# Four-layer graph network: similarity from divided features, messages multiplied straight from PSUM, small norms left to a further round

## What was changed

- The features are multiplied with their inverse norms once (`unit`), and the similarity of the first round is made from them. In every block the seven operations `scale` (one per chunk: min(rn, cap) times the transposed weights) and the four `y` (one per pair of chunks: sim times scale) become seven `y`, one per chunk: sim times the transposed weights, read from PSUM.
- The cap that max(nr * nc, 1e-8) puts on small norms is applied only in a further round: the number of rounds is raised by one where the least norm is small, and that round starts over with the former operations.
- ORDER and VORDER are new lists.
- The blocks of the preparation and the ordering end without GpSimd's drain. The edge starts are transposed and stored as rows, and read back as rows.
- In the last pass transposes and uses alternate in runs of four instead of two, and the last 28 uses are sorted by output bank, each bank's way back following its uses.

```diff
...
-        block = l.block()
+        block = l.block(no_gpsimd_drain=True)
...
-            sp.wait_ge(s["find"], 8)
-            view = st_dram.rearrange("(j a h y) -> a h y j", j=NJ, a=2, h=2)
-            for a in range(2):
-                for h in range(2):
-                    sp.dma_start(view[a, h], st[SLOTS * a:SLOTS * a + SLOTS, h:2 * NJ:2],
-                                 allow_slow_non_contiguous=True).then_inc(k["starts"], 16)
+            sp.wait_ge(s["wht_act"], len(cuts) + 1)
+            view = st_dram.rearrange("(j a h y) -> h j a y", j=NJ, a=2, h=2)
+            for h in range(2):
+                sp.dma_start(view[h], st_rows[h:2 * NJ:2, :].rearrange("j (a y) -> j a y", a=2)).then_inc(k["starts"], 16)
             sp.wait_ge(s["stored"], 32)
+            sp.wait_ge(k["starts"], 32)
...
+            nc.scalar.activation(st_rows, ps[0:2 * NJ, 0, 0:P], ACT.Copy).then_inc(s["wht_act"], 1)
...
+            nc.tensor.transpose(ps[0:2 * NJ, 0, 0:P], st[:, :], k["ident"][:]).then_inc(s["wht_pe"], 1)
...
-ORDER = [("sims", 0), ("lot", 0), ("turn", 0), ("lot", 1), ("turn", 1), ("lot", 2), ("sims", 1), ("turn", 2), ("lot", 3),
-         ("prop", 0), ("prop", 1), ("lot", 4), ("lot", 5), ("turn", 3), ("sims", 2), ("turn", 4), ("lot", 6), ("prop", 2),
-         ("prop", 3), ("lot", 7), ("turn", 5), ("lot", 8), ("sims", 3), ("turn", 6), ("lot", 9), ("prop", 4), ("prop", 5),
-         ("lot", 10), ("prop", 6)]
-VORDER = [("hi", 1), ("hot", 1), ("scale", 0), ("sim", 0), ("scale", 1), ("hi", 2), ("y", 0), ("hot", 2), ("add", 0),
-          ("scale", 2), ("sim", 1), ("scale", 3), ("hi", 3), ("y", 1), ("hot", 3), ("add", 1),
-          ("scale", 4), ("sim", 2), ("scale", 5), ("hi", 0), ("y", 2), ("scale", 6), ("sim", 3), ("y", 3),
+ORDER = [("sims", 0), ("lot", 0), ("turn", 0), ("lot", 1), ("sims", 1), ("turn", 1), ("lot", 2), ("lot", 3), ("turn", 2),
+         ("prop", 0), ("prop", 1), ("sims", 2), ("turn", 3), ("lot", 4), ("lot", 5), ("lot", 6), ("lot", 7), ("turn", 4),
+         ("prop", 2), ("prop", 3), ("sims", 3), ("turn", 5), ("lot", 8), ("lot", 9), ("lot", 10), ("turn", 6), ("prop", 4),
+         ("prop", 5), ("prop", 6)]
+VORDER = [("sim", 0), ("y", 0), ("hi", 1), ("hot", 1), ("y", 1), ("sim", 1), ("y", 2), ("hi", 2), ("hot", 2), ("add", 0), ("y", 3),
+          ("sim", 2), ("y", 4), ("hi", 3), ("hot", 3), ("add", 1), ("y", 5), ("hi", 0), ("sim", 3), ("y", 6),
           ("hot", 0), ("add", 2), ("add", 3)]
...
-            sp.dma_start(low_st[:], st_dram[0:NP].rearrange("(c p) -> p c", p=P), allow_slow_non_contiguous=True).then_inc(s["deg"], 16)
-            sp.dma_start(deg[:], st_dram[1:NP + 1].rearrange("(c p) -> p c", p=P), allow_slow_non_contiguous=True).then_inc(s["deg"], 16)
+            sp.wait_ge(k["starts"], 32)
+            sp.dma_start(low_row, st_dram[0:NP].rearrange("(c p) -> c p", p=P)).then_inc(s["deg"], 16)
+            sp.dma_start(high_row, st_dram[1:NP + 1].rearrange("(c p) -> c p", p=P)).then_inc(s["deg"], 16)
...
-                c(nc.vector.tensor_reduce(top[:, 0:1], ps[0:1, PR, 0:P], AX.X, ALU.max))
+                c(nc.vector.tensor_reduce(top[:, 3:4], ps[0:1, PR, 2 * P:3 * P], AX.X, ALU.min))
+                c(nc.vector.tensor_tensor(top[:, 4:5], top[:, 3:4], top[:, 3:4], ALU.mult))
+                c(nc.vector.tensor_scalar(tiny, top[:, 4:5], 1.0001e8, None, ALU.is_lt))
+                c(nc.vector.tensor_reduce(top[:, 0:1], ps[0:1, PR, 0:NB], AX.X, ALU.max))
                 c(nc.vector.tensor_scalar(top[:, 1:2], top[:, 0:1], SLOTS / 2 - 0.5, 1.0 / SLOTS, ALU.add, ALU.mult))
                 c(nc.vector.tensor_scalar(top[:, 2:3], top[:, 1:2], MAGIC, -MAGIC, ALU.add, ALU.add))
+                c(nc.vector.tensor_tensor(top[:, 2:3], top[:, 2:3], tiny, ALU.add))
                 nc.vector.tensor_copy(table[0:1, 0:1], top[:, 2:3]).then_inc(s["rounds"], 1)
...
-            def scaling(v, b, i):
-                h0, nh = CHUNKS[i]
-                n, g, lo = P * nh, i // 2, 512 * (i % 2)
-                dve.wait_ge(s["made"], NG * v + (g + 1))
-                dve.wait_ge(s["at"], NC * v + (2 * NC + i + 1))
-                nc.vector.scalar_tensor_tensor(scale[g % 2][:, lo:lo + n], rn_row[:, P * h0:P * h0 + n], cap[:, bass.ds(b, 1)],
-                                               ps[:, AT, 0:n], ALU.min, ALU.mult).then_inc(s["scaled"], 1)
+                nc.vector.tensor_copy(deg[:], ps[:, PR, P:P + NB]).then_inc(s["degs"], 1)
 
             def similar(v, g):
-                dve.wait_ge(s["made"], NG * v + (g + 1))
+                dve.wait_ge(s["scaled"], NC * v + (2 * g - 1 if g >= 2 else g))
                 dve.wait_ge(s["pos"], NG * v + (g + 1))
                 nc.vector.scalar_tensor_tensor(side(sim[g % 2], g), both(g), coef[:, 1:2], side(pos, g),
                                                ALU.mult, ALU.add).then_inc(s["sgn"], 1)
 
-            def weigh(v, g):
-                n = wide(g)
-                dve.wait_ge(s["propped"], NC * v + (2 * NC + (2 * g - 1 if g >= 2 else g)))
+            def weigh(v, b, i):
+                h0, nh = CHUNKS[i]
+                n, g, lo = P * nh, i // 2, 512 * (i % 2)
+                here = slice(lo, lo + n)
+                dve.wait_ge(s["propped"], NC * v + (2 * NC + (i - 2 if i >= 4 else min(i - 1, 1))))
                 dve.wait_ge(s["sgn"], NG * v + (g + 2))
-                dve.wait_ge(s["scaled"], NC * v + (min(2 * g + 2, NC) + 1))
-                nc.vector.tensor_tensor(y[g % 2][:, 0:n], sim[g % 2][:, 0:n], scale[g % 2][:, 0:n], ALU.mult).then_inc(s["made"], 1)
+                dve.wait_ge(s["at"], NC * v + (2 * NC + i + 1))
+                if isinstance(v, int):
+                    nc.vector.tensor_tensor(y[g % 2][:, here], sim[g % 2][:, here], ps[:, AT, 0:n], ALU.mult).then_inc(s["scaled"], 1)
+                else:
+                    dve.wait_ge(s["scaled"], NC * v + (i + 1))
+                    nc.vector.scalar_tensor_tensor(scale[:, 0:n], rn_row[:, P * h0:P * h0 + n], cap[:, bass.ds(b, 1)],
+                                                   ps[:, AT, 0:n], ALU.min, ALU.mult).then_inc(s["made"], 1)
+                    dve.wait_ge(s["made"], NC * (v - NB) + (i + 1))
+                    nc.vector.tensor_tensor(y[g % 2][:, here], sim[g % 2][:, here], scale[:, 0:n], ALU.mult).then_inc(s["scaled"], 1)
...
+                        nc.vector.tensor_tensor(unit[:, 0:NP // 2], whT[:, 0:NP // 2], rn_row[:, 0:NP // 2], ALU.mult)
...
+                    nc.vector.tensor_tensor(unit[:, NP // 2:NP], whT[:, NP // 2:NP], rn_row[:, NP // 2:NP], ALU.mult)
...
+            def restart():
+                c = Chain(dve, s["degs"], 11)
+                dve.wait_ge(s["added"], NG * NB + 1)
+                dve.wait_ge(s["peak"], 2)
+                c(nc.vector.tensor_scalar(kept[:, 1:2], ps[:, PR, 0:1], -1.0, 1.0, ALU.mult, ALU.add))
+                held = k["passed"][:, :, :].rearrange("p g n -> p (g n)")
+                c(nc.vector.tensor_scalar(held, held, kept[:, 1:2], None, ALU.mult))
+                c(nc.vector.scalar_tensor_tensor(st[:], kept[:, 1:2].to_broadcast([P, 2 * NJ]), float(SLOTS), st[:], ALU.mult, ALU.add))
+                c(nc.vector.tensor_scalar(st[:], st[:], -float(SLOTS), None, ALU.add))
...
-                    ins = mm(ps[:, SIM + i % 2, 0:P * nh], wh_b[par][rows, :], whT[rows, P * h0:P * (h0 + nh)], True)
+                    by = unit if isinstance(v, int) else whT
+                    ins = mm(ps[:, SIM + i % 2, 0:P * nh], wh_b[par][rows, :], by[rows, P * h0:P * (h0 + nh)], True)
...
-                pe.wait_ge(s["made"], NG * v + (g + 3))
+                pe.wait_ge(s["scaled"], NC * v + (i + 2))
...
-            for q in range(0, len(steps), 2):
-                for after in (q + AHEAD, q + AHEAD + 1):
-                    if after < len(steps):
-                        turn_g(after)
-                for now in (q, q + 1):
-                    if now < len(steps):
-                        use(now)
+            in_turn = len(steps) - AHEAD
+            for q in range(0, in_turn, RUN):
+                for after in range(q + AHEAD, min(q + AHEAD + RUN, len(steps))):
+                    turn_g(after)
+                for now in range(q, min(q + RUN, in_turn)):
+                    use(now)
+            copied(len(steps) - 2)
+            copied(len(steps) - 1)
             for bank in range(4):
-                back(bank)
+                for b in range(NB - AHEAD // NC, NB):
+                    for i in range(2 * bank, min(2 * bank + 2, NC)):
+                        use(b * NC + i)
+                if bank:
+                    back(bank - 1)
+            back(3)
...
-                act.wait_ge(s["used"], len(steps) - NC + min(2 * bank + 2, NC))
+                act.wait_ge(s["used"], len(steps) - AHEAD + AHEAD // NC * min(2 * bank + 2, NC))
...
```

(78 more changed lines are left out.)

2 lines of the change are left out of this document (1 added, 1 removed).

## The computation

```python
h = maximum(layernorm(x), 0)
Wh = h @ W + b                                  # layer 0
sc = softplus(deg_coeff[0] * deg_v + deg_coeff[1])
dot = sum(Wh[row] * Wh[col], -1)
sim = dot / maximum(nr * nc, 1e-8)              # nr, nc: norms of Wh[row], Wh[col]
base = adj_v * sc * (row != col)
prop_pos = segment_sum((base * relu(sim))[:, None] * Wh[col], row)
prop_neg = segment_sum((base * -relu(-sim))[:, None] * Wh[col], row)
x = x + scale * (coeff[0] * prop_pos + coeff[1] * prop_neg + coeff[2] * Wh)
# layer 1: three propagation steps with degree-normalised weights
# layer 2: aggregate, then two dense products with relu
# layer 3: gate = sigmoid(edge_feature @ W_edge + b_edge)
#          out = segment_sum(gate * xp[col], row) / maximum(count, 1)
```

## The kernel as it stood

| | us |
|---|---|
| median of 3 runs | 1260.1 |
| profiled execution | 1254.54 |
| its span | 1252.9 |
| TensorE busy in the span | 981.5 (78%) |
| VectorE busy | 965.8 (77%) |
| ScalarE busy | 637.6 (51%) |
| GpSimd busy | 197.0 (16%) |
| mean granted clock of TensorE | 0.911 |

### Profiler output for the unedited kernel

One profiled execution on the slowest core, in us unless ns is written; L12 is line 12 of the kernel. 1 busy time (PEld: TensorE's weight loads), 2 busy tenths in 40 slices (PEclk: granted clock), 3 DMA queues, 4 the chain that ended last, 5 costly groups with the idle time before them and its releaser, 6 DMA issues. The chain is left out here.

```text
span 1252.9 us, 34953 instructions
## 1 busy us (share of the span) xinstructions
PE 981.5 (78%) x14812; PEld 666.6 (53%) x14812; DVE 965.8 (77%) x1438; ACT 637.6 (51%) x2058; POOL 197.0 (16%) x316
## 2 busy tenths in 40 slices
PE   0881478777777777777777777389999899999997
PEld 0540444444444444444444444189999887754554
DVE  8883799999999999999999998756679624533332
ACT  1841555555555555655555654299993212322221
POOL 4723521112211121111211120000000000000000
PEclk9895688999989898999889999589999898899999
DMA  9936312212321222122321223492000060666611
GB/s 220 251 42 40 121 67 94 81 81 103 137 81 81 81 120 121 81 81 81 140 101 81 81 100 140 152 416 97 2 2 1 29 288 3 216 252 227 251 53 26
DMA packets 37351, 144.75 MB, mean 116 GB/s; under 512 B 21148, under 2 KB 21692, under 8 KB 30268
## 3 DMA queue, kind: packets, MB, share of 16 engines
q1 hardware_dynamic: 32012, 133.20, 29.1%
q0 software_dynamic: 2912, 7.92, 3.2%
q10 hardware_dynamic: 2256, 1.23, 0.4%
HBM read 78.63 MB, written 63.71 MB: 114 GB/s over the span
## 5 line engine op out<-in xcount | busy, mean ns | idle before, releaser
L1086 PEld LDWEIGHTS b_ps<-b_mv,b_soh 64*128 64x128 bf16 x9600 | 170.8, 98 | 138.4 <-DVE b_mv L991 42.8
L1086 PE MATMUL b_ps<-b_mv,b_soh 64*128 64x50 bf16 (+1 forms) x9600 | 198.5, 193 | 31.1 <-DVE b_mv L991 23.3
L1299 PE MATMUL layers_ps<-layers_u,layers_c 128*128 128x192 bf16 x2500 | 214.0, 250 | 11.3 <-ACT layers_u L1492 8.7
L1299 PEld LDWEIGHTS layers_ps<-layers_u,layers_c 128*128 128x128 bf16 x2500 | 210.5, 99 | 17.1 <-DVE layers_y L1632 8.0
L903 ACT ACTIVATE b_c_row<-b_ps 128x300 bf16<-128x300 f32 (+1 forms) x275 | 114.6, 417 | 196.7 <-PE b_ps L1086 192.8
L991 DVE TENSOR_TENSOR b_mv<-b_mv,b_parts 128x2808 bf16<-128x2808 bf16 x100 | 149.4, 1494 | 0.0
L1781 DVE COPY layers_c<-layers_ps 128x512 f32<-128x512 f32 (+1 forms) x87 | 55.4, 636 | 109.7 <-PE layers_ps L1422 109.7
L915 ACT ACTIVATE b_pos<-b_ps,k_coef 128x1024 f32<-128x1024 f32 x100 | 93.0, 930 | 83.4 <-PE b_ps L1086 83.4
L1501 ACT ACTIVATE k_passed<-layers_c 128x128 bf16<-128x128 bf16 x450 | 131.3, 292 | 0.0
L1086 PE MATMUL b_ps<-head_whT,b_wh_b 64*128 64x512 f32 (+1 forms) x350 | 115.0, 706 | 20.5 <-DVE b_sim L1020 14.5
L987 DVE TENSOR_TENSOR b_soh<-k_numbers,b_bits 128x2304 bf16<-128x2304 bf16 x100 | 123.0, 1230 | 0.0
(11 more groups left out here) (261 smaller groups left out, 1202.3 us busy)
## 6 DMA issues: line engine op xcount, KB each, us to landing
layers_c<-g_blocks SPq DMA_DIRECT2D x25, 1600.0 KB, 6.7
g_blocks<-b_g_row SPq DMA_DIRECT2D x13, 1600.0 KB, 8.7
c_blocks<-b_c_row SPq DMA_DIRECT2D x25, 800.0 KB, 3.4
g_blocks<-head_odd SPq DMA_DIRECT2D x12, 1600.0 KB, 8.2
layers_c<-c_blocks SPq DMA_DIRECT2D x12, 1600.0 KB, 26.8
prep_attr<-in_edge_attr SPq DMA_DIRECT2D x2, 1883.0 KB
prep_attr<-in_edge_attr SPq DMA_DIRECT2D x1, 1876.0 KB
rec<-sort_rec SPq DMA_DIRECT2D x1, 1209.0 KB, 4.4
```

Of the source, the lines that this page charges most:

```text
L1086: return nc.tensor.matmul(out, lhsT, rhs, start=start, stop=True, skip_group_check=True)
L1299: return nc.tensor.matmul(out_, lhsT, rhs, start=start, stop=True, skip_group_check=True)
```

## Expected

The prediction took VectorE, busy 98.94 of 100 us, to bound the build stage. It summed 83 (blocks) + 9 (seam) + 8 + 3 (last pass) - 5 (costs) = 98 us, giving 1162 us, with 1136 to 1194 us 8 times in 10.

## On the chip

Faster: a run takes 8.3% less time than it did.

The changed kernel takes 1153.8 us (median of 4 runs, 1149.57 to 1163.1) where the one before takes 1259.9 (4 runs, 1257.72 to 1262.08). The ratio is 0.917, with a 95% interval of 0.913 to 0.921. The profiled execution has a span of 1151.1 us against 1252.9.

The account below looks back on a forecast made before the run.

Parts of the forecast that it names:

- the blocks: Build stage: a block takes 22.2 us, 3.3 us less, 25 times, about 83 us gained.
- the costs: The two unit products and the longer degree chain cost 5 us.
- the seam: Between preparation and build stage, GpSimd idle 18.33 us: without the drains perhaps 9 us go.
- the last pass: Runs of four halve the changes of kind, at most 12 us, estimated 8; the sorted end gives 3.
- a floor of 21.3 us a block: Build stage: VectorE's work per block falls by about 3.9 us and rises 0.3, to about 21.3 us.
- The fifth of the gain said to be lost: Build stage: a fifth lost as the single transpose bank's product also waits for similarity and former use; 22.2 us a block.
- The strongest way to slower: Build stage: all seven y wait about 0.8 us for transposes, block 26.9 us, kernel 1280 us; chance of slower 0.03.
- the sorted end: Last pass: the sorted end gives 3 us.

## Afterwards

### Why the prediction was right

**The main cause.** The kernel became faster because VectorE set the pace of the build stage's 25 blocks, and each block lost about 4 us of its work: VectorE was busy 25.3 us of a 25.7 us block before and 21.2 us of a 22.7 us block after. With the blocks as they were and everything else changed the kernel took 1232.2 us instead of 1153.8. With the removed `scale` put back into the changed kernel the blocks took 27.35 us and the kernel 1272.1 us, where the kernel before took 1255.5 beside it. The build stage gave three quarters of the 102 us of the two profiles, 74 us from the first similarity on. The new place of the products in VectorE's list is part of it: with both lists as near to the former ones as can be, the lesser work took 1330.5 us.

**Some luck in the sum.** The prediction said 98 us in all, and the two profiles differ by 102. That is closer than its terms: the blocks gave 9 us less than forecast and the costs were 1 us higher, while the seam gave 4 more and the last pass 2, another 5 us are one execution's clock, and 2 us came in stretches that were forecast at nothing.

**What bounds the stage, and the removed work.** The prediction took VectorE for the bound, with a floor of 21.3 us a block after the change, and 681 ns for a `y` out of PSUM. Measured: 21.2 us and 683 ns. Blocks at full TensorE clock take 21.8 us, so VectorE still bounds those.

**The fifth of the gain said to be lost.** The prediction gave 22.2 us a block, and 22.72 were measured: of 4.1 us of VectorE's work 3.0 were gained, more than a quarter was lost, and the term was 74 us, not 83. The reason given was the hand-over of the single transpose bank to a product that also waits for the similarity and for an earlier product's use. The place is right: from 300 to 700 us VectorE is idle 32.4 us, and 26.4 of them are a `y` waiting for its transposes. The reason holds only in part, as in the blocks of 21.8 us almost nothing is waited for. What the loss goes with is TensorE's granted clock: twelve of 23 blocks take 21.8 us and eleven 23.4 to 24.3 us; of 14 of these blocks the six of 21.8 us had 1.00, the eight longer ones 0.93. Rows of such a block in the timeline of the changed kernel:

```profile
410.19 1.98 PE L1116 MATMUL b_ps<-b_y,b_u_b 128*64 128x512 f32 x4
...
412.09 1.78 PE L1116 MATMUL b_ps<-b_unit,b_wh_b 64*128 64x512 f32 x4
...
417.82 0.66 PE L1170 MATMUL b_ps<-k_ident,head_odd 128*128 128x128 f32 x4
...
418.41 1.08 PE L1116 MATMUL b_ps<-b_y,b_u_b 128*64 128x512 f32 x4
...
418.62 0.69 DVE L1043 TENSOR_TENSOR b_y<-b_sim,b_ps 128x512 f32<-128x512 f32 x1 [1.69 <-PE b_ps L1170]
```

The four matmuls that use a `y` (`prop`) take 1.98 us in the first row and 1.08 in the fourth: the first falls into a stretch at 1.2 GHz (granted clock 0.55 from 410.2 to 413.8 us), the other runs at 2.4. TensorE had stood idle 1.53 us for VectorE's one-hots just before that stretch, but it does so at that place in blocks at full clock too, so these rows don't tell what lets the clock fall. The transposes behind it come late, and a `y` waits 1.69 us, where at full clock it waits for nothing. Nine blocks of the kernel before had a clock of 0.87 to 0.94 and took 25.4 to 26.7 us with 25.2 to 25.4 us of VectorE's work, so the lower clock cost less then. Nor is a full clock enough: with TensorE's former list the clock was 0.99 and nearly every block took 22.56 us, as VectorE waited in another place, ahead of `sim` (17.8 us in 400). The Trainium skill, in TensorE: Matmul & The Clock Gate, section on HAM oscillation, describes a kernel whose TensorE clock falls in its idle stretches and rises again with work. The windows here, 0.93 and 1.00 from block to block of the same work, agree that it goes up and down within one loop; that an idle stretch makes it fall isn't shown by them, as the 1.53 us stand in both kinds of block.

**The strongest way to slower.** The prediction named one: every `y` waits about 0.8 us for its own transposes, and the kernel ends at 1280 us. The fused product can make the kernel slower, but not by that wait. With the fused product in lists as near to the former ones as can be the blocks took 30.04 us and the kernel 1330.5 us, with VectorE busy only 73% of the time, and a `y` waited for its transposes 0.6 us a block in all. TensorE instead waited 7.8 us a block for the `y` that frees the bank, and VectorE then 6.2 us a block for TensorE's other products. What avoids it is the place of `sim` and `y` in VectorE's list: with the new list there and TensorE's former one the kernel took 1157.8 us. The prediction didn't see that the two lists weigh so differently.

**The seam.** The gain was forecast as 9 us, from the drains. The seam, between the preparation and the build stage, gave 13.0 us in the two profiles: GpSimd's idle gap shrank by 15.7 us, and the work ahead of it ended 2.7 us later. The drains are the smaller part: with them put back the gap was 7.69 us instead of 2.64, and it was 18.33 before. So the forecast's 9 us named the wrong cause for most of the gain. The rest, 10.6 us, went with storing the edge starts by rows. The packets of the whole program fell by 9,688, about the 3,328 elements of the store plus twice the 3,200 of the two loads. The hardware DMA queue from 80 us to just behind the first similarity, before and after (packets, MB, share of 16 engines in 80 and 72 us):

```profile
q1 hardware_dynamic: 10823, 3.66, 24.2%
```

```profile
q1 hardware_dynamic: 1146, 3.74, 13.0%
```

About the same bytes took half the engines' time with a tenth of the packets. The Trainium skill, in DMA: Bandwidth & Descriptors, section on why small descriptors are slow, names a fixed overhead per packet, and these two lines agree with it. With drains in both, GpSimd's six indirect transfers ahead of the seam landed after 14.8 us beside the element-wise store and after 3.0 us beside the row-wise one. That the end of the stage had waited for them is argued; no run put the element-wise store back alone.

**The last pass.** Forecast as 8 us from runs of four and 3 from the sorted end; measured 12.3 (with runs of two as the only difference the stretch took 162.4 us, with runs of four 150.1) and 1.0. The prediction allowed at most 12 us for halving the changes of kind and discounted it to 8. Four chunks transposed and four used took 4.06 us with runs of two and 3.76 with runs of four; over the 37 groups of the pass that is 11 us of the 12.3. The discount was unfounded.

**The costs.** 5 us were forecast for the unit products (two, of 1.8 us on VectorE each) and the longer chain of operations on the degrees, and the stretch from the start of the build stage up to the first similarity grew by 5.6, from 45.7 to 51.3. The size is right by luck, as the unit products aren't the reason: without them, with the former blocks, the stretch took 51.5 us as well. In the changed kernel TensorE has pauses of about half a microsecond between small groups of the first block's matmuls, for which the profile names no releaser:

```profile
124.85 0.27 PE L1116 MATMUL b_ps<-b_mv,b_soh 64*128 64x75 bf16 x6 [0.47 <-issue]
125.61 0.23 PE L1116 MATMUL b_ps<-b_mv,b_soh 64*128 64x75 bf16 x4 [0.49 <-issue]
126.32 0.18 PE L1116 MATMUL b_ps<-b_mv,b_soh 64*128 64x50 bf16 x1 [0.48 <-issue]
```

Before, the same block ran in groups of 36 matmuls and more. What causes the pauses, and whether they make the whole 5.6 us, stays open.

**A gain that isn't the change's.** The transposes ahead of the last pass's first use took 35.5 us before and 30.3 after, a stretch forecast as unchanged. Windows of that stretch, in the kernel before, after, and with the drains back:

```profile
1053.95:1089.47 35.52, 33.29 (x203) 26.80 (x202) 17.64 (x34) 13.36 (x27) 0.00 (x0) 0.81 0.42 146
```

```profile
970.66:1001.00 30.34, 27.82 (x210) 23.20 (x210) 18.34 (x35) 13.62 (x28) 0.00 (x0) 1.00 0.51 181
```

```profile
983.20:1019.50 36.30, 34.06 (x210) 27.41 (x209) 18.34 (x35) 13.93 (x28) 0.00 (x0) 0.81 0.42 151
```

The kernel with the drains has the code of the changed one there and takes 36.3 us at a clock of 0.81, where the changed one had 1.00. The other five kernels of the experiments took 34.2 to 36.3 us at 0.80 to 0.85. These 5 us are the granted clock of one execution.

### What to carry to other kernels

Where one engine is busy 99% of a stage, look there first for work to take off: here 4.1 us less a block gave 3.0 us. Where the removed operation also handed a single buffer back, see to it that the one that does so now comes early enough in that engine's list. With the former blocks the kernel took 1232.2 us, with the fused product 1153.8 us in one order and 1330.5 us in another. Look at what frees each single buffer before and after a fusion, and at which in-order list delays it.

### What the runs showed of the hardware

- One fused kernel in two orders of the same instructions ran at a granted clock of 0.96 and of 0.79 in the build stage (300 to 700 us). With TensorE's former list and VectorE's new one it was 0.99, and a block took as long as at 0.96 within 0.1 us (22.77 and 22.72 us).
- An f32 product of 512 columns took VectorE 683 ns with one operand in PSUM and 692 ns with both in SBUF, so moving the operand to PSUM cost nothing.
- At the end of a stage in which GpSimd issues indirect transfers it was idle 18.3 us with element-wise stores in flight and drains, 7.7 us with row-wise stores and drains, and 2.6 to 2.8 us with row-wise stores and no drain.
- From 80 us to just behind the first similarity, 3.66 MB in 10,823 packets took 24.2% of the 16 DMA engines' time over 80 us, and 3.74 MB in 1,146 packets took 13.0% over 72 us.
